# Keeping 73 instead of 60 of a group's 120 right-hand tiles split in HBM

**Trace summary.** How to read it: one execution, slowest core, us unless ns; L and a number is a source line. 1 busy time by engine, 2 the same in 40 slices (tenths; PEclk the granted TensorE clock), 3 DMA queues, 4 the chain that set the end, 5 groups by cost and what they waited for, 6 DMA issues and landing times.

```text
span 1915.3 us, 26437 instructions
## 1 busy us (share of the span) xinstructions
PE 1871.5 (98%) x8688; PEld 1539.6 (80%) x8688; DVE 1519.1 (79%) x2936; ACT 1003.1 (52%) x1756; POOL 0.9 (0%) x6
## 2 busy tenths in 40 slices
PE   6999999999999999999999999999999999999998
PEld 4777787888888888788887888878888788888887
DVE  6889787776678978889789897898888897887534
ACT  5656465656665455455554555545554445543332
POOL 0000000000000000000000000000000000000000
PEclk8999999999999999999999999999999999999999
DMA  6788978879788668777677776786777867868886
GB/s 231 275 279 316 358 275 301 297 222 316 243 309 303 223 229 288 229 272 224 225 275 252 261 230 216 264 291 219 241 236 235 293 212 237 282 210 272 272 279 243
DMA packets 174217, 499.59 MB, mean 261 GB/s; under 512 B 19842, under 2 KB 24066, under 8 KB 165890
## 3 DMA queue, kind: packets, MB, share of 16 engines
q1 hardware_dynamic: 174082, 497.91, 76.9%
HBM read 415.52 MB, written 82.31 MB: 260 GB/s over the span
## 4 chain that ended last, share of the span: by engine, by line
PE 56%; DVE 1%; issue 1%; DMA 0%; ACT 0%; SPq 0%; DVEq 0%; ACTq 0%
PE main_ps L1253 15%; PE main_ps L1255 14%; PE main_ps L1254 14%; PE layer_ps L1253 3%; PE layer_ps L1255 3%; PE layer_ps L1254 3%; PE spare_ps L1331 1%; PE side_ps L1331 1%; PE side_ps L1336 1%; PE spare_ps L1336 1%; DMA right<-right_kept 0%; DVE acc L1057 0%; DVE x1t L1040 0%; DVE left L909 0%; DVE right L909 0%
## 5 line engine op out<-in xcount | busy, mean ns | idle before, releaser
L1253 PE MATMUL main_ps<-right,left 128*128 128x512 f32 x1824 | 732.5, 402 | 5.7 <-DMA right<-right_kept 2.5
L1255 PE MATMUL main_ps<-right,left 128*128 128x512 f32 x1824 | 715.5, 392 | 0.0
L1254 PE MATMUL main_ps<-right,left 128*128 128x512 f32 x1824 | 713.3, 391 | 0.0
L802 ACT CAST right<-raw 128x512 fp32r<-128x512 f32 x584 | 358.9, 620 | 375.8 <-PE main_ps L1255 340.9
L909 DVE TENSOR_TENSOR right<-raw,right 128x512 fp32r<-128x512 f32 x584 | 397.5, 687 | 160.6 <-ACT right L802 158.7
L1255 PEld LDWEIGHTS main_ps<-right,left 128*128 128x128 f32 x1824 | 343.1, 188 | 76.4
L1253 PEld LDWEIGHTS main_ps<-right,left 128*128 128x128 f32 x1824 | 343.5, 188 | 70.6 <-DMA right<-right_kept 3.1
L1254 PEld LDWEIGHTS main_ps<-right,left 128*128 128x128 f32 x1824 | 344.6, 189 | 63.9
L1040 DVE STREAM_TRANSPOSE x1t<-rows 32x256 f32<-32x256 f32 x672 | 292.8, 436 | 10.8
L909 DVE TENSOR_TENSOR act_lo<-act,act_hi 128x512 fp32r<-128x512 f32 x256 | 175.5, 688 | 91.4 <-ACT act_hi L781 86.7
L773 ACT ACTIVATE act<-layer_ps,sess_raw 128x512 f32<-128x512 f32 x256 | 176.0, 688 | 61.6 <-PE layer_ps L1255 61.2
(11 more groups left out here) (101 smaller groups left out, 2009.1 us busy)
## 6 DMA issues: line engine op xcount, KB each, us to landing
right<-right_kept SPq DMA_DIRECT2D x392, 512.0 KB, 4.7
raw<-w SPq DMA_DIRECT2D x288, 256.0 KB, 5.1
raw<-right_sums SPq DMA_DIRECT2D x256, 256.0 KB, 4.6
out<-acc SPq DMA_DIRECT2D x64, 512.0 KB, 7.3
right_kept<-right SPq DMA_DIRECT2D x60, 512.0 KB, 5.0
rows<-x SPq DMA_DIRECT2D x29, 1024.0 KB, 7.9
sums<-w SPq DMA_DIRECT2D x16, 1024.0 KB, 7.2
right_sums<-sums SPq DMA_DIRECT2D x16, 1024.0 KB, 6.0
```

The lines of the kernel that those rows point to most:

```text
L802: nc.scalar.copy(right[:, slot_of(g, n), 0], raw[:, raw_slot(g, n)]).then_inc(w_hi_ready, 1)
L1253: nc.tensor.matmul(out_, left_hi, right_hi, start=start, stop=False, skip_group_check=resumed)
L1254: nc.tensor.matmul(out_, left_hi, right_lo, start=False, stop=False, skip_group_check=resumed)
L1255: return nc.tensor.matmul(out_, left_lo, right_hi, start=False, stop=stop, skip_group_check=resumed)
```

**Timings so far.**

| what | before |
|---|---|
| median of 3 runs | 1918.88 us (1916.4 to 1919.57) |
| profiled execution | 1917.15 us, span 1915.3 us |
| TensorE busy | 1871.5 us (98%) |
| TensorE weight loads | 1539.6 us (80%) |
| VectorE busy | 1519.1 us (79%) |
| ScalarE busy | 1003.1 us (52%) |
| DMA | 499.59 MB, 261 GB/s, main queue 76.9% of 16 engines |

**Task.**

```python
# layer 0: per-sample session weights, masks by channel count and sequence length
h = gelu(einsum('bct,bch->bht', xm, W_sess[ids]) + b)       # 128 -> 256
x = x + tmask * (einsum('bht,hs->bst', h, W2) + b2)          # 256 -> 128
# layer 1: dense 2048 x 2048 plus a gated low-rank part (8 experts of rank 16, top 2)
base = einsum('btd,od->bto', x, W)
h = einsum('btd,erd->bter', x, A)
x = x + base + SCALING * einsum('bter,bte,eor->bto', h, gates, B)
```

**Patch.** The constant list `KEPT` is made with another rule for the tiles of stages 0, 2, 3 and the low-rank tiles among them (all except stages 1 and 4, where the identity tiles stay the kept ones). Before, every tile with an even number was kept; now two of three are, those whose number isn't divisible by 3. Of the 88 tiles this concerns, 57 are kept in place of 44. The HBM tensor `right_kept`, the stores in group 1 and the loads from group 2 on follow from the list; the code that uses it isn't changed.

```diff
-KEPT = [n for n, entry in enumerate(TILES) if (is_identity_tile(entry) if entry[8] in (1, 4) else n % 2 == 0)]
+KEPT = [n for n, entry in enumerate(TILES) if (is_identity_tile(entry) if entry[8] in (1, 4) else n % 3 > 0)]
```

**Effect.** Faster: a run takes 0.5% less time than it did.

The changed kernel takes 1907.54 us (median of 5 runs, 1906.28 to 1909.95), the kernel before, on the same chip, 1916.85 us (5 runs, 1915.5 to 1919.57). The ratio is 0.995, with an interval of 0.9936 to 0.9965: 9.3 us less. The forecast was 1916 us, within 1909 to 1922.

What follows compares the result with a forecast made beforehand. TensorE was taken to set the pace, with only its idle time to win: 1918.9 us, less 4 us at the group handovers, plus 1 us for later landings, gives 1916 us, range 1909 to 1922.

Steps and rivals of the forecast that it cites:

- TensorE as the limit, with only its idle time to win: In the seven groups after the first TensorE is busy 233.43 of 235 us; no matmul changes, so only idle time can move.
- Most of the VectorE and ScalarE work off the path: In the last six groups, 54 us of VectorE and 48 us of ScalarE work go, almost all of it off the path.
- The gain where one group hands over to the next: At each handover VectorE is full and TensorE idles; about one split fewer saves at most 0.7 us for each of six.
- may be twice: Matmuls start closer together than they last, so small gaps hide in TensorE's busy time; true loss may be twice the idle time.
- The starting value: The time of the kernel before from which the forecast was counted, 1918.9 us.
- Later landings, 1 us: Kept loads, with DMA share rising from 0.74 to about 0.79: a few land later, adding 1 us to the total.
- The feared case: Denser 512 KB loads collide with other traffic; 1 us lost in each of six groups, nothing won: 1925 us; slower, chance 0.17.

**Why the prediction of 1916 us was wrong.**

**The main cause.** The kernel works in eight groups, each over a list of 120 weight tiles (136 in the first); a tile is either split on the chip, by a ScalarE cast and a VectorE subtraction, or read as kept, already split, from HBM. TensorE sets the pace, but twice in each of the groups 2 to 6 (the middle groups) it waited for VectorE, whose in-order queue had no idle time for 26 to 32 us ahead of the wait. The change takes two splits out of the queue ahead of the layer-0 product at tile 41 and three out of the one ahead of the group's end. TensorE then waits 0.61 and 1.40 us less, 2.01 us in each of five groups (the first two and the last stand apart), 10.05 us in all. Two losses of 0.97 and 1.58 us leave 7.5 us; the timed runs gave 9.3 us (ratio 0.995, 0.9936 to 0.9965). It is shown by runs, all beside 1918.0 us before: with four subtractions of 684 ns put back on VectorE in each group from group 1 on, the changed kernel took 1917.17 us, and each middle group was longer again by 1.47 of the 2.01 us; with four copies on ScalarE in their place it took 1908.14 us; and with the new rule in only those two stretches, 4 more tiles kept in place of 13, 1909.6 us.

**TensorE as the limit, with only its idle time to win: right, if the waits inside its busy time are counted.** The same 8,688 matmuls run in the same order, and the step between neighbours stays at 0.228 us. The Trainium skill (Perfetto Trace Analysis, Identifying the Most-Contended Engine) says that matmul busy share is a poor measure of the distance to the limit, as matmuls are pipelined. The trace agrees: 98% before and after, with 9.6 us of the span gone between, 5.1 of them counted as busy.

**Most of the VectorE and ScalarE work off the path: right.** VectorE lost 45 us and ScalarE 43 us of busy time, where 54 and 48 were expected (the sum took full records, which overlap: a split's place in a full VectorE queue is 0.60 us and not 0.687), and the time fell by a fraction of that. With the new rule everywhere except in the two stretches, 9 more tiles were kept and the gain was 2.3 us (1915.68 against 1918.0 us).

**The gain where one group hands over to the next, "about one split fewer", 4 us: the step that failed.** The place and the mechanism were right (VectorE is full there, and TensorE waits for its additions), the size was not. The prediction looked at a window of 5 us around the handover and counted the splits in it. But VectorE had been full since tile 100, 32 us earlier, and a split anywhere in that stretch delays everything behind it. Counted over the stretch the splits go from nine to six, and the handover gives 1.40 us in each of five groups, 7.0 us, where 0.7 in each of six had been put. That waits hide inside busy time had been said, and "may be twice" was about the right factor for it (0.67 us of idle time at one handover, 1.40 us gained); it wasn't put into the sum.

**The second place, at tile 41: missed.** The prediction took the handover for the only spot with something to win. A wait of 0.68 us recurs there in each group, worth 0.61 us to the change, 3.1 us in all. The profile gives it as "issue", and it was passed over as time that no engine owes. The product reads a tile that VectorE had finished 0.11 us before, in both kernels; two splits fewer in VectorE's queue ahead of it brought it forward. Both terms together are worth 10.1 us in place of 4.

**The starting value.** The forecast was counted from 1918.9 us, the median of three runs; five runs gave 1916.85 us. The gain it meant was 3 us, and 9.3 us were measured. From 1918.9 us the same 9.3 us would have led to 1909.6 us, so that the time fell below 1909 us took the mis-sized gain and these 2.0 us together.

**Later landings, 1 us: the sign was right, the size low.** Kept loads land in 5.2 us (median) in place of 4.7. One of them, 9.70 us long in the last group, held TensorE for 1.04 us. These are the chain of waits and TensorE's timeline of the changed kernel:

```profile
1854.97 9.70 DMA right<-right_kept
```

```profile
1864.72 0.50 PE L1253 MATMUL main_ps<-right,left 128*128 128x512 f32 x1 [1.04 <-DMA right<-right_kept]
```

Such a late landing also occurs before the change (8.72 us, at 801.76 us, with 0.8 us of waiting), and the kernel with the ScalarE copies, which keeps the same 73 tiles, lost only 0.4 us in its last group (182.64 against 182.24 us). The one with the subtractions on VectorE, also with 73 kept tiles, lost 0.99 us there, the one with the new rule only outside the two stretches (69) 1.42 us, and the one with it only inside them (64) 0.12 us. So the added kept loads probably cost something in the last group (the one with 69 tiles waited 1.0 us for them there), and how much is in part chance. The feared case, a load late once or twice in every group, did not come: TensorE's waits for kept loads from 480 us on went from 0.8 to 1.2 us.

**Group 1, 0.97 us longer: not foreseen.** At its end ScalarE waited 4.5 us for the raw tiles of the low-rank sums, where it had waited 2.7 us (555 to 590 us). The matmul at tile 118, which waits for VectorE's addition, then started 1.01 us after its neighbour in place of 0.23. The kernel with the rule only elsewhere, with 9 more stores, doesn't lose this (217.57 us, as before), while the one with the rule only in the stretches, with 4 more, does (219.04 us), as do the two with work put back (219.03 and 219.26 us). So the number of stores is not the cause; whether it is their place near the end of the group or the order of the splits there was not tried.

**What to carry to other kernels.**

When a limiting engine waits briefly on another one, go back on that other engine's timeline to its last idle time: everything in its queue since then is on the path, and each operation taken out of that stretch is worth its whole step in the queue (here 0.60 us) until the gap is closed; outside it, it was worth nothing here. Count what a change removes in those stretches, not in the whole kernel or in the few microseconds around the gap. Check a wait that the profile puts down to "issue" against the end of each tile that the instruction reads, above all if it recurs in every period; and compare start times of the same matmul, since a wait shorter than a matmul's overlap stays hidden.

**What was not expected of the hardware.**

Back-to-back VectorE operations of 684 ns start 0.60 us apart (1037.30 to 1038.49 us for two, 1038.49 to 1039.09 us for one), so a split in a full queue costs 0.60 us, not the 0.687 us of its record. The group's period shows the same step: one split fewer shortened it by 0.60 us. The Trainium skill (PSUM — Partial Sum Buffer, Engine vs sequencer instructions) says that the queues of VectorE and ScalarE are strictly in order; the trace agrees: with the split of tile 107 as the only one fewer in the full stretch, the wait eleven tiles further on became shorter.
